# Placement of the second chunk's splat matmuls and pairing of the value matmuls in a splat-attention layer

### Which function is being tuned?

```python
scores = einsum('bhid,bhjd->bhij', q, k) / sqrt(hd)
std_out = out_proj(softmax(where(mask, scores, neg)))
gauss = exp(-0.5 * sum(diff * diff, -1) / scales**2)     # diff = x - splat position
dirp  = tanh(einsum('bhsnd,hnd->bhsn', diff, dirn))
splat_attn = einsum('bhin,bhjn->bhij', amp_b * qg, kg) + strength * einsum(..., amp_b * qg * qd, kg * kd)
gsa_out = out_proj(softmax(where(mask, scores + sensitivity * splat_attn, neg)))
attn = (1.0 - blend) * std_out + blend * gsa_out
x = layernorm(x + attn);  x = layernorm(x + ffn_2_of_4(x))
```

### Which lines change?

Three things are changed in the order of work; no arithmetic is.

1. In the lead-in, "bt" of chunk 1 moves ahead of three of the four projections of chunk 1 in A_LATER, VectorE's reads of the weight transposes, projections and "bt" are spread among the first plain maxima, and the eight feature matmul groups of chunk 1 (four "gauss", four "dirp") are placed one at a time ahead of every fourth item, beginning ahead of item 9 of 40, where they stood in twos ahead of every sixth, beginning ahead of item 13. "v" 0 stands ahead of the last two items, where it stood ahead of the last four. constant_rows(2) moves on GpSimd from before chunk 1's features to after maxima(0).
2. Up to step 83, values are no longer done after each step but for two steps at once after each odd step: 41 times in pairs 0 to 6. From step 84 they are done as before. "turn_out" of (p, 0) moves from kt = 2 to kt = 3 in pairs 0 to 6.
3. "yt" in step 95 moves behind values(93).

```diff
-    A_LATER = ([("wt", 2), ("wt", 3)] + [("proj", 1, w, hf) for w in range(2) for hf in range(2)] + [("bt", 1)]
+    A_LATER = ([("wt", 2), ("wt", 3), ("proj", 1, 0, 0), ("bt", 1), ("proj", 1, 0, 1), ("proj", 1, 1, 0), ("proj", 1, 1, 1)]
...
-    late = first_items(1, False) + first_items(1, True)
     n0 = len(guided0) // 2
-    before = ([use("wt", 2), use("wt", 3), ("mul", 2), ("lo", 2), plain0[0], ("mul", 3), plain0[1], ("lo", 3),
-               use("proj", 1, 0, 0)] + plain0[2:] + [read("wt", 2), read("wt", 3), use("proj", 1, 0, 1)] + guided0[:n0]
-              + [read("proj", 1, 0, 0), use("proj", 1, 1, 0), read("proj", 1, 0, 1)] + guided0[n0:n0 + 2]
-              + [use("proj", 1, 1, 1), use("bt", 1), read("proj", 1, 1, 0)] + guided0[n0 + 2:]
-              + [read("proj", 1, 1, 1), read("bt", 1)])
-    UNIT = 6
-    for n, it in enumerate(late):
-        f = TPG + n // UNIT
+    before = ([use("wt", 2), use("wt", 3), ("mul", 2), ("lo", 2), plain0[0], ("mul", 3), read("wt", 2), ("lo", 3),
+               use("proj", 1, 0, 0), plain0[1], read("wt", 3), use("bt", 1), use("proj", 1, 0, 1), plain0[2],
+               read("proj", 1, 0, 0), plain0[3], use("proj", 1, 1, 0), guided0[0], read("bt", 1), guided0[1],
+               read("proj", 1, 0, 1), use("proj", 1, 1, 1)] + guided0[2:n0]
+              + [read("proj", 1, 1, 0), read("proj", 1, 1, 1)])
+    queue = guided0[n0:] + first_items(1, False) + first_items(1, True)
+    chunk1 = [use(k, *f) for f in features[TPG:] for k in ("gauss", "dirp")]
+    UNIT = len(queue) // len(chunk1)
+    for n, it in enumerate(queue):
         if n % UNIT == 0:
-            before += [use("gauss", *features[f]), use("dirp", *features[f])] if f < len(features) else [use("v", 0)]
+            before.append(chunk1[n // UNIT])
+        if n == len(queue) - UNIT // 2:
+            before.append(use("v", 0))
         before.append(it)
...
-        if g == 1 and kt == 2:
+        if g == 1 and kt == (3 if p < PAIRS - 1 else 2):
             here.append(("turn_out", p, 0))
...
-            for b in range(1, NB):
-                constant_rows(b)
+            constant_rows(1)
...
             maxima(0)
+            constant_rows(2)
...
                     for _ in range(4 // len(parts[s])):
-                        if mine:
+                        if mine and mine[0][0] != "yt":
                             item(mine.pop(0))
                 for it in mine:
-                    item(it)
-                if s >= PV_LAG:
+                    if it[0] != "yt":
+                        item(it)
+                if s < last_steps:
+                    if s % 2 == 1 and s >= PV_LAG + 1:
+                        values(s - PV_LAG - 1)
+                        values(s - PV_LAG)
+                else:
                     values(s - PV_LAG)
+                for it in mine:
+                    if it[0] == "yt":
+                        item(it)
```

### Where does the old version spend its time?

One profiled execution on the slowest core, in us unless ns is written; L12 is line 12 of the kernel. 1 busy time (PEld: TensorE's weight loads), 2 busy tenths in 40 slices (PEclk: granted clock), 3 DMA queues, 4 the chain that ended last, 5 costly groups with the idle time before them and its releaser, 6 DMA issues.

```text
span 401.5 us, 6713 instructions
## 1 busy us (share of the span) xinstructions
PE 382.3 (95%) x2234; PEld 253.3 (63%) x2234; DVE 307.2 (77%) x900; ACT 231.2 (58%) x451; POOL 125.9 (31%) x173
## 2 busy tenths in 40 slices
PE   7996999999999999999999999999879899999995
PEld 7674658565565665665565565664435488888884
DVE  2779489998899798798899889887014457999955
ACT  4865243575676666676675776676774827443100
POOL 8578773203302212312312311473495200000000
PEclk9999699999999999999999999999998999999999
DMA  7142665100540450450450458000000000000003
GB/s 211 30 100 43 102 103 92 14 0 5 85 76 4 76 85 4 78 84 0 73 92 2 66 97 306 14 2 0 5 0 2 0 2 0 2 1 0 2 0 105
DMA packets 12906, 19.69 MB, mean 49 GB/s; under 512 B 5492, under 2 KB 8564, under 8 KB 12872
## 3 DMA queue, kind: packets, MB, share of 16 engines
q1 hardware_dynamic: 10328, 18.18, 22.8%
q0 software_dynamic: 1536, 1.07, 1.5%
q10 hardware_dynamic: 1008, 0.02, 0.1%
HBM read 5.26 MB, written 1.05 MB: 16 GB/s over the span
## 4 chain that ended last, share of the span: by engine, by line
PE 84%; DVE 6%; ACT 4%; POOL 3%; DMA 2%; issue 1%; SPq 1%; DVEq 0%; ACTq 0%
PE ps L961 19%; PE ps L935 17%; PE ps L900 17%; PE ps L861 7%; PE ps L763 6%; PE ps L765 6%; PE ps L764 6%; DVE ps L1260 3%; PE ps L922 2%; PE ps L825 2%; ACT pr L711 2%; DMA x_sb<-_attn_hidden_states_dram 1%; PE ps L845 1%; POOL wu_lo L548 1%; DVE mpart L1253 1%
## 5 line engine op out<-in xcount | busy, mean ns | idle before, releaser
L711 ACT ACTIVATE pr<-ps 128x512 f32<-128x512 f32 (+2 forms) x320 | 157.2, 561 | 80.5 <-PE ps L961 79.2
L1260 DVE CUSTOM_DVE_ANT_0 ps<-ps,causal 128x512 f32<-128x512 f32 (+3 forms) x256 | 145.8, 615 | 21.4 <-PE ps L900 19.6
L961 PE MATMUL ps<-q_st,k_st 67*128 67x512 f32 (+7 forms) x384 | 126.8, 373 | 0.3
L900 PE MATMUL ps<-k_st,q_st 65*128 65x512 f32 (+5 forms) x384 | 116.5, 359 | 1.8 <-DVE mpart L1260 1.3
L961 PEld LDWEIGHTS ps<-q_st,k_st 67*128 67x128 f32 (+1 forms) x384 | 68.0, 190 | 67.9 <-ACT pr L711 42.4
L935 PE MATMUL ps<-pr,vx 128*32 128x512 f32 (+3 forms) x768 | 82.5, 502 | 1.1 <-ACT o_sb L697 1.1
L557 POOL TENSOR_SCALAR_AFFINE_SELECT pr<-pr 128x512 f32<-128x512 f32 x64 | 40.7, 637 | 116.5 <-ACT pr L711 116.5
L900 PEld LDWEIGHTS ps<-k_st,q_st 115*128 115x128 f32 (+1 forms) x384 | 68.3, 191 | 13.9 <-DVE mpart L1260 5.5
L1253 DVE TENSOR_REDUCE mpart<-ps 128x1 f32<-128x384 f32 (+2 forms) x96 | 55.0, 597 | 8.4 <-PE ps L900 8.3
L1260 DVE DVE_READ_ACCUMULATOR2_ANT mpart<- 128x1 f32 x256 | 36.2, 141 | 0.0
L935 PEld LDWEIGHTS ps<-pr,vx 128*32 128x32 f32 x768 | 15.2, 108 | 23.7 <-ACT pr L711 13.3
(11 more groups left out here) (190 smaller groups left out, 496.6 us busy)
## 6 DMA issues: line engine op xcount, KB each, us to landing
q_st<-base_hiq SPq DMA_DIRECT2D x28, 64.0 KB
k_st<-base_hik SPq DMA_DIRECT2D x28, 64.0 KB
q_st<-feat_hiq SPq DMA_DIRECT2D x28, 64.0 KB
k_st<-feat_hik SPq DMA_DIRECT2D x28, 64.0 KB
x_sb<-_attn_hidden_states_dram SPq DMA_DIRECT2D x4, 256.0 KB, 4.7
raw<-in_L_ffn_w_gate_dram SPq DMA_DIRECT2D x1, 1024.0 KB, 4.8
raw<-in_L_ffn_w_up_dram SPq DMA_DIRECT2D x1, 1024.0 KB, 7.9
wd<-in_L_ffn_w_down_dram SPq DMA_DIRECT2D x1, 1024.0 KB, 9.9
```

The lines of the kernel that those rows point to most:

```text
L711: act.activation(pr[:, s % NP, 2 * hh + vs[0]:2 * hh + vs[-1] + 1, d:BANK], src, ACT.Exp, scale=SCALE).then_inc(exp_done, 1)
L900: mm = pe.matmul(ps[:, slot, at:at + n], q_st[b][0:rows, hh, i * P:(i + 1) * P], k_st[b][0:rows, hh, first:first + n], start=(v == v0), st ...
L961: mm = pe.matmul(ps[:, bank, j * width:(j + 1) * width], k_st[b][0:rows, hh, kt * P:(kt + 1) * P], q_st[b][0:rows, hh, q:q + width], start ...
L1260: ins = dve.tensor_tensor_reduce(out=ps[:, slot, at:at + n], in0=ps[:, slot, at:at + n], in1=causal[:, BANK - n:BANK], scale=1.0, scalar=- ...
```

### What were the times without the change?

| | us |
|---|---|
| median of 3 runs | 402.3 (401.74 to 403.64) |
| the profiled execution | 403.28 |
| its span, first to last instruction | 401.5 |
| TensorE busy | 382.3 (95%) |
| VectorE busy | 307.2 (77%) |
| ScalarE busy | 231.2 (58%) |
| GpSimd busy | 125.9 (31%) |
| mean granted TensorE clock | 0.987 |

### What happened to the run time?

Run time went down by 1.4%.

| | before | after |
|---|---|---|
| median, us | 402.2 (401.7 to 403.6) | 397.06 (396.1 to 397.7) |
| ratio, 95% interval | | 0.986 (0.983 to 0.990) |
| profiled execution | 403.28 | 397.7 |
| its span | 401.5 | 396.0 |

The forecast was 397.2, of parts that were to give 5.9, -1.2 and 0.4 us. The total hides two errors that cancel, so the parts have to be read one by one. I cut both spans at three marks that every kernel of this case has: the first projection matmul, the transpose of pair 0's maxima (L906 before, L908 after: lines of TensorE moved by 2, of VectorE by 10), and the first values of the last pair, step 84, behind the emptying of bank 7 (289.26 before, 284.53 after).

The account below looks back on a forecast made before the run. VectorE and TensorE were taken to bound the lead-in by turns, TensorE the pair stage. Terms -5.9, +1.2 and -0.4 gave -5.1 us: 398.2 from the profiled 403.28, median 397.2; forecast 394 to 399.5 (chance 0.48), range 390.5 to 401.

Parts of the forecast that it names:

- What bounds each stage: Lead-in bound by VectorE, TensorE, then VectorE, never both at work; pair stage by TensorE, busy 194.2 of 195 us.
- Both waits named as the lead-in's: Lead-in: TensorE's 3.79 us for VectorE's read of "bt", and VectorE's 7.6 us in all for maxima matmuls.
- Part 1: Lead-in: the new order brings the transpose of pair 0's maxima 5.9 us sooner, between 4.5 and 6.4.
- the chain of item 38, "v" 0 to 2 and the transpose: End of lead-in: item 38 issued at about 54.9, then TensorE's "v" groups and items, transpose at about 60.1.
- The term taken at nothing there: Lead-in: VectorE's waits among the feature groups taken as zero, because the ring of four covers the gap.
- A fall of the clock: Rival, lead-in: the clock falls after all behind the new 1.4 us wait; some 3 us lost, 400.2 us; chance 0.15.
- Part 2: Pair stage: joining values in twos saves 8.0 us but ring waits take it back; net +1.2 us.
- The waits that the ring gives back: Pair stage: steps 8 and 9 lose 0.9 us net of the joint in pairs 0 to 5; "turn_out" waits 0.4 to 0.5.
- the joint: Pair stage: joining two value blocks saves 0.195 us, seam between them free; bounds 0.1 and 0.33; 41 joints give 8.0 us.
- The rival in which the ring bridges the double blocks: Pair stage: half or more of the ring's waits don't come; part 2 is -3 to -9 us, 387 to 393.5; chance 0.25.
- Part 3: End: values(93) fills TensorE's 0.7 us wait ahead of "yt", bank 7 emptied sooner; -0.4 us (0 to -0.8).
- The memsets: Lead-in, GpSimd: moving buffer 2's memsets, 5.5 us, behind the sending of the maxima gains and delays nothing.

Follow-up runs that it names:

- e2: Values in twos, the turn at kt 3 and "yt" behind values(93), with the lead-in of the kernel before; 401.11 us, ratio 0.995 to the kernel before.
- e4: Changed kernel with values regrouped, still six joints a pair, none between local steps 8 and 9; 390.95 us, ratio 0.970 to the kernel before.
- e8: Against e4: the values of local step 7 given alone behind step 9, so five joints a pair; 390.16 us, ratio 0.969 to the kernel before.
- e9: Against e4: values of local steps 4 and 5 given singly behind steps 6 and 7, five joints a pair; 390.2 us, ratio 0.968 to the kernel before.
- e0: The changed kernel unaltered, run again for a second trace and more times; 395.53 us, ratio 0.981 to the kernel before.
- e1: Changed kernel with the new lead-in and moved memsets only, values after each step and "yt" as before; 398.82 us, ratio 0.991 to the kernel before.
- e6: Against e4: 16 small transposes put into TensorE's wait ahead of projection (1, 0, 1); 391.08 us.
- before_again: The kernel before, unchanged, run again for a second trace; 402.48 us, ratio 0.9991 to the kernel before.
- e5: Against e4: chunk 0's second low half put ahead of VectorE's read of the third weight; 390.97 us.
- e7: Changed kernel with the memsets of buffer 2 back ahead of chunk 1's features; 396.66 us, ratio 0.984 to the kernel before.

### Where the prediction was right, and where it was not

**What bounds each stage: right.** Both waits named as the lead-in's are gone and their time with them; in the pair stage e2, e4, e8 and e9 change nothing but the order of TensorE's work, and the time follows it.

**Part 1, forecast -5.9 (4.5 to 6.4): measured -4.4 to -5.4, and -3.8 between the two profiled executions.** Where the clock does not fall in the new lead-in the distance is 50.34 to 50.40 us (e0, e1, e6; e9 has 50.35), against 55.77 and 54.80 in the two traces of before and 54.92 in e2. Two terms made the forecast too large. First, the old lead-in: VectorE's longest wait for a maxima matmul was 5.2 us in the one trace that I had and is 4.3 in before_again and 4.41 in e2, where the low clock behind "bt" ended sooner; 0.9 us of the forecast gain was that one execution's. Second, the new one: items 37 and 38 (384 and 512 keys, the row at 56.34) were issued from 56.34 on in e0, item 38 thus at about 56.5. e0 started 0.88 later than before, so that is 55.6 on the old scale and not 54.9. "v" 0 followed at 56.75 and took 1.44 us (1.5), the items 0.46 (0.4), the last two "v" groups 2.92 (2.9). So the chain of item 38, "v" 0 to 2 and the transpose was right and began 0.7 us late, and so was VectorE: from the product to the end of the fortieth item it took 30.6 us in e0 (29.39 to 59.97), against 30.0 in the count (28.51 to 58.5). The term taken at nothing there is VectorE's waiting for the items: in e0 it has gaps of 0.16 to 0.25 us ahead of one item in most groups (45.27 to 45.43, 50.22 to 50.47, 54.91 to 55.15, 58.38 to 58.62), too short to be listed as waits.

**A fall of the clock, forecast at 0.15 and +3 us.** It is more frequent and cheaper. Of nine traces with the new lead-in five show a clock of 0.83 or less somewhere between 33 and 49 us (after, e4, e5, e7, e8), and these need 51.3 to 52.0 us instead of 50.4: 0.9 to 1.6 us. The long wait of before was followed by a fall in all three traces that have it.

**Part 2, forecast +1.2: measured -2.5.** This is the step that failed. The waits that the ring gives back were right in place and nearly in size: steps 8 and 9 cost 0.85 us more than before (180.01 to 186.63 is 6.62, against 183.83 to 189.6, 5.77), forecast 0.9, which is 1.2 us of waits less a joint of 0.33, forecast 1.1 less 0.195; "turn_out" waits 0.41, forecast 0.4 to 0.5. The term that was mis-sized is the joint: 0.195 us taken, with the seam as free. Here is the joint from rows of after. Two blocks of 512 in one take 1.86 us, two of 0.99 take 1.98: the seam gives back 0.12. With the two ends of 0.195 it is 0.32, and by that the 0.33 that I had as one bound (only the columns count inside a joined block) was the value. The step wrong in it is the seam: I read 0.60 us for 256 columns beside 0.99 for 512 as lengths in line with one another, though 0.60 is 0.43 of columns and 0.17 around them. That place is no seam between two blocks that are both ready: the block behind it, at 318.50, needs GpSimd's mask, which ends at 318.36 in the trace of before (317.72 and 0.64). Six joints a period at 0.33, and the waits, account for every period. The last column is read from differences of starts, against the same places where nothing waits (before for after, e8 for steps 10 and 11 of e4 and e9):

| kernel | joints a pair | 30.80 less 0.33 each | measured | left over | waits seen |
|---|---|---|---|---|---|
| after | 6 | 28.82 | 30.46 | 1.64 | 1.6 |
| e4_groups | 6 | 28.82 | 29.54 | 0.72 | 0.73 |
| e8_split_joint | 5 | 29.15 | 29.57 | 0.42 | 0.41 |
| e9_split_early | 5 | 29.15 | 29.39 | 0.24 | 0.3 |

In after these are 1.2 us at steps 8 and 9 and 0.41 ahead of "turn_out"; in e4 0.41 there and 0.32 in the gaps of steps 10 and 11; in e8 the 0.41 alone (172.47 to 173.12); in e9 the gaps alone. No run changed a joint without changing a wait with it, so the 0.33 rests on the lengths of the blocks and on this table, not on a run of its own.

The trace of after has the weight loads as rows, with minimum, median and maximum. Those of the values (L937) are 32 columns wide:

```profile
L937 PEld LDWEIGHTS ps<-pr,vx x768: 106/109/154, 75.6 to 313.3; 128*32 128x32 f32 x192
L902 PEld LDWEIGHTS ps<-k_st,q_st x384: 186/190/331, 28.7 to 271.4; 65*128 65x128 f32 x182, 115*128 115x128 f32 x10
L924 PEld LDWEIGHTS ps<-ident,o_sb x64: 138/141/144, 86.3 to 314.7; 128*128 128x128 f32 x64
L908 PEld LDWEIGHTS ps<-ident,mrow x8: 108/108/110, 63.8 to 273.9; 128*64 128x64 f32 x8
```

ns. L902 loads 128 columns, L924, the transposes, as many, and L908 64. The Trainium skill ("TensorE: Matmul & The Clock Gate", LDWEIGHTS) has columns over 1.2, 107 ns for 128 columns. As the length of a load this trace does not show it: 128 columns last 190 or 141 ns, and 64 last as long as 32. With 0.107 as all that a joint saves, the prediction had 4.4 us for 41 joints; 0.33 a joint is three times that.

**The rival in which the ring bridges the double blocks** (-3 to -9) did not happen: the waits came, and it was the saving that was larger. In e4, with the same number of joints at other places, it did: -7.8 us from the transpose to step 84 (215.35 against 223.20). The waits came from where the blocks stood, not from the ring's four places.

**Part 3, forecast -0.4 (0 to -0.8): nothing.** Step 94's block waits 0.83 us for GpSimd's mask, behind ScalarE's exponentials; moving work ahead of it in TensorE fills a gap that ends at the same time. ScalarE starts these exponentials at 310.73, right behind a table load of 1.28 us, 2.37 us behind the start of step 92's block, and before 2.36 (315.96). I had looked at the wait of TensorE ahead of "yt" alone and not at what comes due next. No run has part 3 alone; this is read from the two traces.

**The memsets: right**, nothing gained or lost that the medians can tell (e7). GpSimd's masks started at 71.60 behind them, and nobody waited.

**The sum** of -5.1 us stands against -5.5 in the two spans, by errors that cancel: the start +1.57 (not forecast, chance), the lead-in 2.06 us less gained than forecast (about 1.5 of them the fall of the clock in that execution), part 2 3.66 us more gained, the end 0.37 more (before_again has 111.60 there, so that is within what equal kernels differ by). That the median came out at 397.06 beside a forecast of 397.2 is luck; the same kernel had 395.53 in its second session.

### What carries over to other kernels?

Joining blocks of another shape saves their switches, but only where the engine that feeds on the work between them has something in its ring: put the joints where the consumer is ahead, leave single blocks where the ring is full, and count the waits that a regrouping creates before counting its savings. When a trace shows a wait followed by a slow clock, take a second trace of the same kernel before pricing it; one execution's fall cost 0.9 us more than the next one's. And a total that agrees says nothing about its terms: one kernel with each part alone (e1, e2) showed two errors that the sum had hidden.

### What did the runs show of the hardware?

- A change from full matmuls to values (32 columns of the array) and back costs 0.32 to 0.33 us: 0.195 at the ends and 0.12 to 0.13 in the block itself, which inside a joined block is gone (0.43 us from one four of matmuls to the next, 178.61 to 179.04 in after). That is more than a weight load's 0.19 or the 0.11 by which two loads start apart (180.01, 180.12 in after).
- The granted clock stays at its lower level while TensorE is busy without a break (e4, 45 to 49 us: 0.65 at 4.00 of 4 us busy). It fell behind waits of 0.2 to 0.3 us in four traces (e4, e5, e7, e8) and not in others with the same waits (e0_again), and behind a wait of 1.7 us in one of eight (after 0.52, e0_again 1.00 at 33.5 to 37). Behind a wait of 3.8 us it fell in three of three.
- In the last pair every trace has such a fall, at places between 284 and 308 us. From the values of step 84 to the end it is 111.2 us (e4) to 112.2 (before) in most, 112.6 in e1 and 112.9 in e7; in e2, with a clock of 0.59 and 0.55 in the two stretches of 4 us from 296 on, it is 114.4.
- A VectorE instruction that meets a GpSimd one can last until that ends: the first of "rows" (128x16) takes 0.67 us in e0_again and the second 1.18 in e7, each ending within 0.04 us of GpSimd's subtraction of a low half; where GpSimd is idle they take 0.17 and 0.18 (before, 64.99 and 65.20). No run was made to separate the two.
- The first projection starts between 10.09 and 11.86 us; in after TensorE waits 1.07 and 0.34 us for input DMAs ahead of it.
